# An attention and mixture-of-experts kernel: the attention input prepared in wide instructions, a second head buffer, another order of the FFN units, and an expert band written by transfers

## The edit

- `xp` gets a second buffer, taken by the parity of the tile. For tiles 1 to 3 all four kinds are prepared together: scaled in one instruction at the end of step (t, 1), quantised in step (t, 2) over 1,024 elements instead of 768, multiplied by the factor in one instruction into a float32 tile `xw` in step (t, 3), copied to float16 by ScalarE (the high half), and subtracted by VectorE in four instructions (the low half). The qx part of step (t + 1, 0) falls away except in tile 0. `zT` is transposed and evacuated one step earlier.
- `cat`, the scaled heads, gets a second buffer, and ScalarE waits for the quantising of the fourth quad back and not of the third. Its place in step (t, 0) moves.
- The up units of the FFN of the first two tiles stand one place earlier, and the down units one place later.
- The band is written by ten small transfers out of a row of ones and not by two `affine_select` of GpSimd; the three copies to the other partitions follow as before. Constants of GpSimd are made in steps (0, 0) and (0, 1) and not in tile 1.

```diff
-UP_AT = {(0, "mid"): (0,), (1, "early"): (1,), (1, "mid"): (2,), (1, "late"): (3,), (2, "early"): (4,), (2, "mid"): (5,),
-         (3, "early"): (6,)}
-DOWN_AT = {(1, "early"): (0,), (1, "mid"): (1,), (1, "late"): (2,), (2, "early"): (3,), (2, "mid"): (4,), (3, "early"): (5,),
-           (3, "end"): (6,)}
+UP_AT = {(0, "early"): (0,), (0, "mid"): (1,), (1, "early"): (2,), (1, "mid"): (3,), (1, "late"): (4,), (2, "early"): (5,),
+         (2, "mid"): (6,)}
+DOWN_AT = {(1, "mid"): (0,), (1, "late"): (1,), (2, "early"): (2,), (2, "mid"): (3,), (3, "early"): (4, 5), (3, "end"): (6,)}
...
-        xp = sb("xp", [P, 4, 2, KC, P], F16)
+        xp = sb("xp", [P, 2, 4, 2, KC, P], F16)
+        xw = sb("xw", [P, 4, KC, P])
...
-        cat = sb("cat", [P, 8, P], BF16)
+        cat = sb("cat", [P, 2, 8, P], BF16)
...
-            sp.wait_ge(band_made, 1)
+            sp.wait_ge(pad_zeroed, 4)
+            for e in range(NE):
+                sp.dma_start(expert_rows[e:e + 1, I * e:I * e + I], ones_row[0:1, :]).then_inc(band_made, 16)
+            sp.wait_ge(band_made, 16 * NE)
             for q in range(1, 4):
                 sp.dma_start(expert_rows[32 * q:32 * q + 32, :], expert_rows[0:32, :]).then_inc(bands_copied, 16)
...
-                    t3, j3 = back(t, j, 3)
-                    act.wait_ge(quant_step, by(20, t3, 5 * j3 + 5))
+                    t4, j4 = back(t, j, 4)
+                    act.wait_ge(quant_step, by(20, t4, 5 * j4 + 5))
...
-                if has(t + 1) and j == 2:
+                if has(t + 1) and j == (2 if t < 0 else 1):
                     act.wait_ge(z_transposed, by(1, t + 1, 1))
...
-                if j == 0:
+                if ffn(t - 2) and j == 0:
                     scale_cat(0)
+                    scale_cat(1)
...
+                if has(t) and has(t + 1) and j == 3:
+                    act.wait_ge(xqkv_step, by(8, t + 1, 7))
+                    act.wait_ge(proj_done, by(16, t - 1, 16))
+                    act.activation(xp[:, (t + 1) % 2, :, 0, :, :], xw[:, :, :, :], ACT.Copy).then_inc(high_ready, 1)
+                tanh("mid")
+                if j == 0 and not ffn(t - 2):
+                    scale_cat(0)
+                    scale_cat(1)
...
                 if has(t) and has(t + 1) and j == 3:
-                    yhi, ylo = split_input(xqkv_step, t + 1, (TQ, TK, TV))
+                    by_kind = "p a c n -> p (a c) n"
+
+                    def yhi():
+                        dve.wait_ge(xqkv_step, by(8, t + 1, 6))
+                        dve.tensor_tensor(xw[:, :, :, :].rearrange(by_kind), xq[:, :, :, :].rearrange(by_kind),
+                                          in_factor[:, :, :].rearrange("p a c -> p (a c)").unsqueeze(2).broadcast_to([P, 8, P]),
+                                          ALU.mult).then_inc(xqkv_step, 1)
+
+                    def ylo():
+                        dve.wait_ge(high_ready, by(1, t, 1))
+                        for ty in (TK, TQ, TV, TX):
+                            last = dve.tensor_tensor(xp[:, (t + 1) % 2, ty, 1, :, :], xw[:, ty, :, :],
+                                                     xp[:, (t + 1) % 2, ty, 0, :, :], ALU.subtract)
+                        last.then_inc(xqkv_step, 1)
...
-                if has(t) and j == 0:
-                    dve.wait_ge(zT_ready, by(1, t, 1))
+                if (t, j) == (0, 0):
+                    dve.wait_ge(zT_ready, 1)
                     scaled_input(TX).then_inc(xx_step, 1)
...
+                if has(t) and has(t + 1) and j == 1:
+                    dve.wait_ge(zT_ready, by(1, t + 1, 1))
+                    dve.tensor_tensor(xs[:, :, :, :], zT[:, :, :].unsqueeze(1).broadcast_to([P, 4, KC, P]),
+                                      inv_in[:, :].rearrange("p (a c) -> p a c", c=KC).unsqueeze(3).broadcast_to([P, 4, KC, P]),
+                                      ALU.mult).then_inc(xqkv_step, 1)
```

More of the change, by code:

```diff
@@ L103, in bass_xattn_moe @@
         expert_rows = sb("expert_rows", [P, 2 * NU * P], BF16)
+        ones_row = sb("ones_row", [1, I], BF16)
         tri = sb("tri", [P, E, E])
@@ L213, in bass_xattn_moe @@
         spread_done, up_done, down_done = sem("spread_done"), sem("up_done"), sem("down_done")
+        high_ready = sem("high_ready")
         zT_ready, condT_ready, raw_ready, v_ready = sem("zT_ready"), sem("condT_ready"), sem("raw_ready"), sem("v_ready")
@@ L400, in _ @@
             identity(ident)
[L403 to L409, removed]
             def setup_later(t, j):
@@ L432, in setup_later @@
                 if (t, j) == (0, 0):
-                    expert_band()
-                if (t, j) == (1, 0):
-                    pool.wait_ge(ln1_pow, by(2, t + 1, 2))
                     identity(ident16)
-                if (t, j) == (1, 2):
+                if (t, j) == (0, 1):
                     made(pool.memset(tri[:, :, :], 1.0))
-                    pool.wait_ge(p_ready, by(4, t, j))
                     made(pool.affine_select(out=tri[:, :, :], in_=tri[:, :, :], compare_op=ALU.is_ge, fill=0.0, base=-1,
@@ L593, in scale_cat @@
                     act.wait_ge(pv_done, by(4, t2, j2 + 1))
-                    t3, j3 = back(t, j, 3)
-                    act.wait_ge(quant_step, by(20, t3, 5 * j3 + 5))
+                    t4, j4 = back(t, j, 4)
+                    act.wait_ge(quant_step, by(20, t4, 5 * j4 + 5))
                     for i in range(4):
                         lc = 4 * half + i
-                        last = act.activation(cat[:, lc, :].rearrange("p (b s) -> p b s", b=2), value_head(lc), ACT.Copy,
+                        last = act.activation(cat[:, j2 % 2, lc, :].rearrange("p (b s) -> p b s", b=2), value_head(lc), ACT.Copy,
                                               scale=inv_smooth[:, 8 * j2 + lc:8 * j2 + lc + 1])
@@ L640, in step @@
                     act.activation(pT[:, :, :].rearrange("p g n -> p (g n)"), bank[T_BANK[1]][:, :], ACT.Copy).then_inc(pT_ready, 1)
-                if has(t + 1) and j == 2:
+                if has(t + 1) and j == (2 if t < 0 else 1):
                     act.wait_ge(z_transposed, by(1, t + 1, 1))
-                    act.wait_ge(xx_step, by(8, t, 1))
+                    if t == 0:
+                        act.wait_ge(xx_step, 1)
                     act.wait_ge(xqkv_step, by(8, t, 1))
@@ L676, in step @@
                     spread_out(2)
-                tanh("mid")
                 if ffn(t - 2) and not last_tile(t - 2) and j == 0:
@@ L689, in step @@
                     spread_out(3)
-                scale_cat(1)
+                if j > 0:
+                    scale_cat(1)
                 if has(t, j):
@@ L704, in _ @@
         def _(dve):
-            dve.memset(expert_rows[0:32, :], 1.0).then_inc(pad_zeroed, 1)
+            dve.memset(expert_rows[0:32, :], 0.0).then_inc(pad_zeroed, 1)
+            dve.memset(ones_row[:, :], 1.0).then_inc(pad_zeroed, 1)
             dve.memset(w_up[:, :, :, FI:256 * NU], 0.0).then_inc(pad_zeroed, 1)
@@ L754, in hi @@
                     dve.wait_ge(s, by(8, t, k + 6))
[L755 to L758, removed]
                     for ty in tys:
                         for c in range(KC):
-                            last = dve.tensor_scalar(xp[:, ty, 0, c, :], xq[:, ty, c, :], in_factor[:, ty, c:c + 1], None,
+                            last = dve.tensor_scalar(xp[:, 0, ty, 0, c, :], xq[:, ty, c, :], in_factor[:, ty, c:c + 1], None,
                                                      ALU.mult)
@@ L768, in lo @@
                         for c in range(KC):
-                            last = dve.scalar_tensor_tensor(xp[:, ty, 1, c, :], xq[:, ty, c, :], in_factor[:, ty, c:c + 1],
-                                                            xp[:, ty, 0, c, :], ALU.mult, ALU.subtract)
+                            last = dve.scalar_tensor_tensor(xp[:, 0, ty, 1, c, :], xq[:, ty, c, :], in_factor[:, ty, c:c + 1],
+                                                            xp[:, 0, ty, 0, c, :], ALU.mult, ALU.subtract)
                     last.then_inc(s, 1)
@@ L810, in step @@
                     clip, binade, magic, push, pull = quantise(
-                        quant_step, t3, cat[:, :, :].rearrange(flat), catm[:, :, :].rearrange(flat),
+                        quant_step, t3, cat[:, j3 % 2, :, :].rearrange(flat), catm[:, :, :].rearrange(flat),
                         catq[:, :, :].rearrange(flat), 20, 5 * j3,
@@ L891, in step @@
                     xclip, xbinade, xmagic, xpush, xpull = quantise(
-                        xqkv_step, t + 1, xs[:, 0:3].rearrange(whole), xm[:, 0:3].rearrange(whole),
-                        xq[:, 0:3].rearrange(whole), 8, 1, nothing)
-                if has(t) and j == 0:
+                        xqkv_step, t + 1, xs[:, :].rearrange(whole), xm[:, :].rearrange(whole),
+                        xq[:, :].rearrange(whole), 8, 1, nothing)
+                if (t, j) == (0, 0):
                     xclip, xbinade, xmagic, xpush, xpull = quantise(
```

(29 more changed lines are left out.)

## The program it belongs to

```python
x = x + xattn(layernorm(x), ctx)      # 64 x 64 tokens of width 256
x = x + ffn(layernorm(x))

def xattn(h, cond):                   # 16 query heads, 8 key/value heads, 128 wide
    z = ln(h)
    for each of q, k, v, qx:          # "kinds" TQ, TK, TV, TX; in_scale has one value per column
        xq = fp8(bf16(clip(z / in_scale, -448, 448)))
        out = (xq * in_scale) @ w.T * w_scale
    kx, vx = cond @ w_kv_x.T
    core = softmax(ln(q) ln(k).T / sqrt(128)) v
    xout = softmax(ln(qx) ln(kx).T / sqrt(128)) vx
    return fp8(bf16(concat(core, xout) / smooth)) @ wproj.T * scale

def ffn(x):                           # 8 experts of 176, two chosen, and a shared part of 352
    return sum over chosen e of weight_e * (silu(x@w1[e]) * (x@w3[e])) @ w2[e] \
         + (silu(x@sw1) * (x@sw3)) @ sw2
```

## Baseline

| | before |
|---|---|
| time, median of 3 runs | 297.21 us (297.16 to 298.62) |
| profiled execution, its span | 297.3 us |
| slowest core of the profile; others | core 6; 292.9 to 295.3 us |
| PE busy (TensorE matmul) | 252.1 us, 85% |
| DVE busy (VectorE) | 228.4 us, 77% |
| ACT busy (ScalarE) | 171.2 us, 58% |
| POOL busy (GpSimd) | 164.4 us, 55% |
| chain that ended last | PE 45%, DVE 21%, POOL 16%, issue 9%, ACT 7% |

### Profiler output for the unedited kernel

One profiled execution on the slowest core, in us unless ns is written; L12 is line 12 of the kernel. 1 busy time (PEld: TensorE's weight loads), 2 busy tenths in 40 slices (PEclk: granted clock), 3 DMA queues, 4 the chain that ended last, 5 costly groups with the idle time before them and its releaser, 6 DMA issues.

```text
span 297.3 us, 6283 instructions; the slowest of 8 cores (292.9 to 297.3 us)
## 1 busy us (share of the span) xinstructions
PE 252.1 (85%) x2071; PEld 183.9 (62%) x2071; DVE 228.4 (77%) x737; ACT 171.2 (58%) x406; POOL 164.4 (55%) x335
## 2 busy tenths in 40 slices
PE   2376788797679779979899989898899989999996
PEld 1034354464546546758577756577477758998995
DVE  6868579999889789897577999995566877776341
ACT  2126479579497666685556765957246776531320
POOL 6439977679368483928437184909237290332031
PEclk9997999999999897999999999999799999999999
DMA  5999999940000400000000001000000000000000
GB/s 82 171 194 234 288 299 226 250 90 2 0 2 2 103 0 0 2 1 2 0 3 0 20 1 37 0 2 2 1 2 0 20 18 2 2 2 2 0 20 18
DMA packets 6576, 15.63 MB, mean 53 GB/s; under 512 B 1104, under 2 KB 3248, under 8 KB 6416
## 3 DMA queue, kind: packets, MB, share of 16 engines
q0 software_dynamic: 2304, 5.24, 11.5%
q1 hardware_dynamic: 4240, 9.98, 11.0%
HBM read 19.60 MB, written 0.52 MB: 68 GB/s over the span
## 4 chain that ended last, share of the span: by engine, by line
PE 45%; DVE 21%; POOL 16%; issue 9%; ACT 7%; DMA 1%; POOLq 0%; SPq 0%; DVEq 0%; ACTq 0%
PE bank L1238 13%; PE bank L1191 7%; PE bank L1250 7%; DVE stats L823 4%; PE bank L1200 4%; PE bank L1163 4%; PE bank L1319 3%; PE bank L1212 3%; POOL raw L507 3%; POOL rstd L500 2%; POOL rstd L501 2%; ACT qkT L560 2%; ACT raw L695 2%; DVE raw L833 2%; DVE xp L769 2%
## 5 line engine op out<-in xcount | busy, mean ns | idle before, releaser
L1200 PE MATMUL bank<-w_attn,xp 128*128 128x512 f16 x192 | 54.4, 412 | 9.8 <-DVE xp L769 9.7
L465 POOL TENSOR_TENSOR act_ff<-gu,combs 128x256 f32<-128x256 f32 x28 | 21.1, 755 | 69.0 <-DVE gu L866 57.5
L1238 PE MATMUL bank<-xnT,w_up 128*128 128x128 f32 x448 | 55.2, 277 | 0.0
L1238 PEld LDWEIGHTS bank<-xnT,w_up 128*128 128x128 f32 x448 | 52.3, 192 | 1.3
L823 DVE BATCH_NORM_STATS2 stats<-raw 128x6 f32<-128x128 f32 x192 | 41.1, 279 | 10.0 <-ACT raw L568 9.7
L1163 PEld LDWEIGHTS bank<-ident,raw 128*128 128x128 f32 x192 | 23.7, 148 | 29.8 <-ACT raw L695 11.9
L1163 PE MATMUL bank<-ident,raw 128*128 128x128 f32 x192 | 31.6, 290 | 12.0 <-ACT raw L695 7.1
L598 ACT ACTIVATE cat<-bank,inv_smooth 128x128 bf16<-128x128 f32 x128 | 36.0, 376 | 9.3 <-PE bank L1212 8.1
L568 ACT ACTIVATE raw<-bank 128x512 f32<-128x512 f32 x48 | 29.5, 614 | 19.2 <-PE bank L1200 9.8
L560 ACT ACTIVATE qkT<-bank,vec,ln_scale 128x512 f32<-128x512 f32 x48 | 38.4, 801 | 0.7 <-PE bank L1163 0.6
L1200 PEld LDWEIGHTS bank<-w_attn,xp 128*128 128x128 f16 x192 | 18.2, 104 | 27.9 <-issue 14.2
(11 more groups left out here) (130 smaller groups left out, 453.4 us busy)
## 6 DMA issues: line engine op xcount, KB each, us to landing
w_attn<-in_w_blocks POOLq DMA_DIRECT2D x12, 256.0 KB, 11.9
w_kv<-in_kv_blocks SPq DMA_DIRECT2D x4, 512.0 KB, 9.5
w_proj<-in_proj_blocks POOLq DMA_DIRECT2D x4, 512.0 KB, 14.3
w_up<-in_w1T SPq DMA_DIRECT2D x1, 1760.0 KB, 15.3
w_up<-in_w3T SPq DMA_DIRECT2D x1, 1760.0 KB, 24.1
w_down<-in_w SPq DMA_DIRECT2D x1, 1664.0 KB, 29.3
xin<-in_x SPq DMA_DIRECT2D x4, 128.0 KB, 5.6
cin<-in_cond SPq DMA_DIRECT2D x4, 128.0 KB, 5.4
```

What stands on the lines that cost most here:

```text
L1200: last = nc.tensor.matmul(dst, xp[:, ty, part, c, :], w_attn[:, i, c, :], start=(c == 0 and part == 0), stop=(c == KC - 1 and part == 1))
L1238: last = nc.tensor.matmul(dst, w_up[:, w, c, at:at + P], xnT[:, fu % 2, c, :], start=(c == 0), stop=(c == KC - 1))
```

## On the chip

Run time went down by 2.6%.

| | before | after |
|---|---|---|
| time, median of four runs each | 297.50 us (297.16 to 298.62) | 289.97 us (288.59 to 290.87) |
| ratio to before | | 0.9742, interval 0.9704 to 0.9781 |
| span of the profiled execution | 297.3 us | 288.8 us |

What follows compares the result with a forecast made beforehand. The prediction took VectorE to bound the second tile and TensorE the third. It counted 3 us won in the second tile and 1 us each in the first, third and fourth: 6 us, so 291.2 us, range 286.5 to 296.

Steps and rivals of the forecast that it cites:

- VectorE sets the pace in the second tile: Second tile: VectorE is busy 44.3 of 50 us and TensorE only 40.7, so VectorE was taken as the limit.
- the wide instructions take 3.1 us a tile off it: Input preparation on VectorE: wide scaling, product and four subtractions in place of 7.3 us of narrow instructions save 3.1 us a tile.
- 1 was forecast: Quantising on VectorE: about 1 us more saved, as five steps no longer run a second time for qx.
- 3 us were counted: Second tile: 3 us won, including the wait at its end for the input of the next tile's first projection.
- At most 4.8 us can be won in a tile with the FFN: Third tile, with the FFN running: TensorE is busy 61.2 of 66 us, so at most 4.8 us can be won.
- 1 us each in the third and fourth: Third and fourth tiles: freed VectorE, earlier up units and second head buffer close TensorE idle time, 1 us each.
- The first tile 1 us shorter: First tile: 1 us won, where only q, k, v preparation changes and GpSimd loses its two band instructions.
- The drain stays: The drain after the tiles: no change in its length was expected.
- The way to a slower kernel: Ten small transfers delay the bands to about 110 us and the float16 copy holds ScalarE up: 299.5 us; slower, chance 0.06.
- The second head buffer helps to close idle time: Third and fourth tiles: named with freed VectorE and earlier up units as closing TensorE idle time, together 1 us each.

## Looking back

### Why the prediction was right in its number and wrong in its main cause

The main cause of the gain is that TensorE no longer waits in the FFN for a late gated product, and the order of the FFN units alone is enough for that. With the two tables of the units as the only change, the kernel took 290.81 us against 297.49 for the kernel before, 6.7 us of the 7.5 that the whole change brings. Before, a down unit at the end of the second step of a tile waited 1.4 us in the third tile and 2.2 us in the fourth for a gated product which GpSimd made only after the head norms and the probabilities, and behind the second of these waits TensorE's granted clock fell on six of eight cores. With the up units one place earlier and the down units one place later, the product has long been there. Which of the two tables does it was not tried. The order is enough but not needed: the rest of the change removes the same wait, and without the order it brings 5.9 us.

Point by point:

- Forecast 291.2 us, range 286.5 to 296; measured 289.97. The sum came out only 1.2 us too high because its terms erred in opposite directions: 4 us were counted in the first two tiles, where the median core gained 1.4, and 2 us in the third and fourth, where it gained 9.0. That the number fits is luck.
- "VectorE sets the pace in the second tile, and the wide instructions take 3.1 us a tile off it." Neither the size nor its value held. Added up by mean durations, scaling, product and subtraction fell from 7.3 to 4.3 us a tile, as forecast; but such durations overlap from one instruction to the next. In a kernel that differs from the changed one only in narrow instructions, eight scalings, eight high parts and eight low parts took VectorE 1.91, 1.41 and 2.16 us, together 5.5, and the wide ones 1.22, 1.22 and 1.44, together 3.9 (core 3, a core of middle length): 1.6 us a tile saved. The quantising fell by 1.2 us by mean durations (1 was forecast). The second tile, for which 3 us were counted, became 1.0 us shorter, 50.5 to 49.5 us between first projections. The wait at its end, which the 3 us were to include, did not shrink: 2.3 us for the attention input before (2.0 on the slowest core), 2.7 us for the band after, and 2.4 us for the input with the band made by GpSimd. The kernel with narrow instructions took 291.66 us, so the width itself is worth 1.7 us.
- "At most 4.8 us can be won in a tile with the FFN; 1 us each in the third and fourth." This step failed most. They became 2.8 and 6.2 us shorter. Two things were overlooked. The order of the units was judged by the freed time and not by what each down unit waits for, though the wait for the gated product could be read in the trace of before (3.6 us in two). And the idle time of TensorE was taken for the bound, while its busy time can fall too: for the same 515 matmuls of the fourth tile it fell from 61.5 to 59.2 us on core 3, whose granted clock in that tile went from 0.97 to 1.00. On the two cores of before that kept the clock it was 59.9 us, so 1.7 of these 2.3 us are the clock's.
- "The first tile 1 us shorter, as GpSimd loses its two band instructions." Half of it came, on the median core: the second tile began at 57.9 us where it had begun at 58.4. The band is worth what was forecast: made by GpSimd again, with all else as in the changed kernel, it puts the second tile's begin at 59.0 us, 1.1 later. Something else in the change takes 0.6 back before that tile begins, and which part does was not tried. On three of the eight cores of the profiled run the second tile began only at 59.9 to 60.2 us. On one of these the granted clock was 0.58 between 24 and 36 us, against 0.91 on a core whose second tile began at 57.3.
- "The drain stays." Right: 51.7 and 51.8 us.
- The way to a slower kernel, that the ten small transfers bring the band too late and ScalarE's copy holds its values and heads up. Both happened, and cost little; the 299.5 us given for it were not worked out from a sum. Issue took 6.9 us (6 forecast), and TensorE waited 2.7 us for the band, but the attention input was awaited at the same place: with the band by GpSimd the stretch up to the third tile's begin was 0.4 us shorter, counted from 7 us into the second tile, and the third tile 0.5. That kernel took 288.31 us against 289.97; the intervals of the two ratios (0.9667 to 0.9720 and 0.9704 to 0.9781) overlap a little, so it is left open which is faster. ScalarE's copy took 1.06 us and put ScalarE's values and scaled heads of the same step 0.8 us later than before, 55.45 to 56.25 and 55.92 to 56.73 us on core 3. The first 7 us of the second tile are 0.8 us longer than before, which fits the copy but was not tried alone.
- "The second head buffer helps to close idle time." Alone, with the order of ScalarE that goes with it, it made the kernel slower: 300.14 us beside 298.02, ratio 1.0076. TensorE came earlier to the gated product that was late, waited 5.9 us there instead of 3.6, and lost its clock behind that wait in the third tile on five of eight cores, where before it had lost it on none. Once that wait is gone it seems to help: added to the preparation and the band it took the ratio from 0.9859 to 0.9816, though the two intervals (0.9827 to 0.9890 and 0.9787 to 0.9846) overlap a little; the fourth tile became 1.0 us shorter by it.

The parts overlap. Preparation and band without the rest gave 293.88 us beside 298.02, and that too removes the wait for the gated product. VectorE is rid there of the qx work in the first step of a tile, and in the fourth tile GpSimd begins the head norms 2.8 us before the up unit of the second step, where before it began them 0.2 us ahead of it; the qx work was not put back alone, so this is read from the traces and not tried. All but the order gave 291.63 us, and putting the order on top of that is worth only 1.7 us, where alone it is worth 6.7.

The slowest core hides part of the gain. The last matmul of the median core ends 10.3 us earlier than before (282.2 against 292.5 us), while the measured time fell by 7.5, and in the run that was profiled three cores were some 2 to 3 us longer in the first tile.

### What to carry to other kernels

Read for each wait of the busiest engine which instruction ends it and what stands ahead of that instruction on its own engine; a consumer moved one place later can be worth more than microseconds of work taken off a busy engine. TensorE's idle time is not the bound of what a tile can win, as matmuls behind a wait may run at the lower clock: look at the granted clock in a window just behind each long wait. Mean durations of short instructions in a row add up to more than the engine's time (7.3 against 5.5 us here): take the stretch from the timeline. Parts of a change that attack one wait don't add up, and a part that only brings TensorE sooner to a wait can lose time alone and gain it in company.

### What the runs showed of the hardware

- The same wait cost more on some cores than on others. Behind a wait of 2.19 us in the fourth tile, four matmuls of 512 columns took 3.37 us instead of 1.88, at a mean granted clock of 0.72; on two cores of eight the clock stayed after the same wait, and the tile was 1.7 us shorter. The length of the wait alone doesn't tell: a wait of 1.42 us in the third tile left the clock at 1.00, and one of 2.84 us at the same place, in the kernel with the head buffer alone, brought it to 0.66, but in that kernel's fourth tile five of eight cores kept 1.00 behind a wait of 3.0 us.
- Recorded durations of neighbouring VectorE instructions overlap. In the kernel before, a low part of the input has a mean of 348 ns on the slowest core, while six in a row took 1.61 us on core 3, 0.27 us each.
- A transfer of 0.3 KB in one row landed after 1.9 us, one of 112 KB after 2.3, and each took about 0.57 us to issue (medians, slowest core). The Trainium skill, "DMA: Bandwidth & Descriptors", section "Anatomy of one DMA — SWDGE (gpsimd) path", gives about 2.0 us as the fixed part of a transfer issued from GpSimd by software, whatever its size. The transfers here went through SyncE's hardware queue, so they don't test that figure; they landed in about that time.
